# Last Mamba batch's output projection by block, attention prologue in another order, a head's sums turned at key tile 5

### What is the reference?

```python
def reference(x, ...):
    # x: (8, 1024, 256) f32
    x = _layernorm(x + mamba(x))          # d_in 512, state 16, conv 4, selective scan
    x = _layernorm(x + attention(x) + moe(x))
    return x

# mamba, the end of it
y = _selective_scan(hs, delta, A, Bm, Cm, D)
y = y * silu(res)
return y @ w_out.T                        # (1024, 512) @ (512, 256) for each batch

# attention and experts (16 heads of 16, 8 experts, top 2)
qkv = (x @ W_qkv + b_qkv).reshape(B, S, 3, 16, 16)
attn = softmax(einsum('bqhd,bkhd->bhqk', q, k) / 4)
attn_out = einsum('bhqk,bkhd->bqhd', attn, v)
gate = softmax(x @ W_gate + b_gate)       # the two largest are kept: combine
moe_out = einsum('bsef,bse->bsf', einsum('bsd,edf->bsef', x, W_experts) + b_experts, combine)
```

### Which lines change?

Three things are changed. (1) For the last Mamba batch a new `last_out(t, first, last)` gives each of the 8 token tiles a PSUM bank of its own (`LAST_OUT`), and issues the products of channel blocks 0 to 2 of tiles 0 and 1 in units 56 and 57, those of tiles 2 and 3 before the last `add`, and those of tiles 4 and 5 behind it; behind the last gate stand channel block 3 of tiles 0 to 5 and all four blocks of tiles 6 and 7. (2) In the attention prologue x1 is loaded ahead of the expert weights; ScalarE inverts the q/k scales before it squares the expert weights, and its function table is asked for early; VectorE splits the q/k weights before it scales the bias row and makes `e_scale`. (3) The sums of a head are turned (TensorE) and normalised (VectorE) at kt 5 of the next head and not at kt 6, and their place in the ring moves with them.

```diff
@@ -205,6 +205,7 @@
         WEIGHTS = 16 * (3 + 2 + 1 + QS * QN + 1 + M)
         RAW = 2
         X_ORDER = (0, 2, 3, 1)
+        LAST_OUT = (6, 7, 2, 3, 4, 5, 0, 1)
         Y, IN, XP = 0, 1, 3
         POOL_M = 1
 
@@ -441,6 +442,14 @@
                     mm = pe.matmul(ps[:, 6 + a % 2, (t % 2) * H:(t % 2 + 1) * H],
                                    yg[:, m, t * P:(t + 1) * P], w_out[:, m, :], start=(m == 0), stop=(m == M - 1))
                 if t % 2:
+                    mm.then_inc(s_o, 1)
+
+            def last_out(t, first, last):
+
+                for m in range(first, last):
+                    mm = pe.matmul(ps[:, LAST_OUT[t], 0:H],
+                                   yg[:, m, t * P:(t + 1) * P], w_out[:, m, :], start=(m == 0), stop=(m == M - 1), skip_group_check=True)
+                if last == M and t % 2:
                     mm.then_inc(s_o, 1)
 
             def x_proj(c, n, m):
@@ -559,6 +568,11 @@
                         x_proj(c, 0, 0)
                     if k == 56 and more:
                         x_proj(c, 1, 1)
+                    if k == 56 and not more:
+                        pe.wait_ge(s_sr, NB * M)
+                        pe.wait_ge(s_yg, NB * M)
+                    if k in (56, 57) and not more:
+                        last_out(k - 56, 0, M - 1)
                     if k == 58 and more:
                         x_proj(c, 2, 2)
                         x_proj(c, 3, 3)
@@ -575,12 +589,17 @@
             prologue()
             for b in range(NB):
                 units(b, b < NB - 1)
-            for grp in range(GR - 3, GR):
-                add(NB - 1, grp)
+            add(NB - 1, GR - 3)
+            add(NB - 1, GR - 2)
+            pe.wait_ge(s_z, NB * U + SZ)
+            last_out(2, 0, M - 1)
+            last_out(3, 0, M - 1)
+            add(NB - 1, GR - 1)
+            last_out(4, 0, M - 1)
+            last_out(5, 0, M - 1)
             pe.wait_ge(s_yg, NB * M + 1)
-            pe.wait_ge(s_sr, NB * M)
             for t in range(TT):
-                out_proj(NB, t)
+                last_out(t, M - 1 if t < 6 else 0, M)
 
         @block.scalar
         def _(act):
@@ -831,8 +850,12 @@
 
                 dve.wait_ge(s_xn, (b + 1) * 16)
                 dve.wait_ge(s_o, b * 4 + (a + 1))
-                to = x_nat[:, 2 * a:2 * a + 2, :].rearrange("p t h -> p (t h)")
-                dve.tensor_tensor(to, to, ps[:, 6 + a % 2, :], ALU.add).then_inc(s_r, 1)
+                to = x_nat[:, 2 * a:2 * a + 2, :]
+                if b < NB:
+                    of = ps[:, 6 + a % 2, :].rearrange("p (t h) -> p t h", t=2)
+                else:
+                    of = ps[:, LAST_OUT[2 * a]:LAST_OUT[2 * a] + 2, 0:H]
+                dve.tensor_tensor(to, to, of, ALU.add).then_inc(s_r, 1)
 
             def ln_sums(b, a):
                 for t in range(2 * a, 2 * a + 2):
@@ -1125,7 +1148,7 @@
                 USERS += [("probs", h, 2 * kt), ("probs", h, 2 * kt + 1)]
                 if kt == 3 and h < HEADS - 1:
                     USERS.append(("rows", h + 1, 0))
-                if kt == 6 and h:
+                if kt == 5 and h:
                     USERS.append(("sums", h - 1, 0))
         SLOT = {user: n for n, user in enumerate(USERS)}
 
@@ -1143,8 +1166,8 @@
             sp.dma_start(ident[:, :], d["ident"]).then_inc(s_wq, 16)
             sp.dma_start(raw_qk, d["w_qk"].rearrange("(k p) n -> p k n", p=P)).then_inc(s_wq, 16)
             sp.dma_start(b_qk[:, :], d["b_qk"]).then_inc(s_wq, 16)
+            load_x(0)
             sp.dma_start(raw_e, d["w_e"].rearrange("(k p) n -> p k n", p=P)).then_inc(s_we_in, 16)
-            load_x(0)
             sp.dma_start(raw_vg, d["w_vg"].rearrange("(k p) n -> p k n", p=P)).then_inc(s_w, 16)
             for j in range(QUARTERS):
                 sp.dma_start(b_e[j * VC:j * VC + E, :], d["b_e"]).then_inc(s_w, 16)
@@ -1404,7 +1427,7 @@
                         weigh_v(b, h, kt - LAG)
                     if turned and kt == 3:
                         turn_max(b, h + 1)
-                    if before and kt == 6:
+                    if before and kt == 5:
                         turn_o(b, h - 1)
                     for work, args in front.get(kt, ()):
                         work(b + 1, *args)
@@ -1499,6 +1522,7 @@
                 for half in range(2):
                     qk_proj(0, n, half)
                 if n == 0:
+                    pe.wait_ge(s_qs, 14)
                     for mt in range(2 * KH):
                         mm = pe.transpose(ps[:, 7, mt * P:(mt + 1) * P], b_row[:, mt * P:(mt + 1) * P], ident[:, :])
                     mm.then_inc(s_bt, 1)
@@ -1521,9 +1545,8 @@
             act.sem_inc(s_p, 2)
             act.sem_inc(s_mr, 1)
             act.sem_inc(s_o, 1)
+            act.preload_act_table(ACT.Ln)
             act.wait_ge(s_const, CONSTS)
-            act.wait_ge(s_we_in, 16)
-            act.activation(sq_e[:, :, :], raw_e.rearrange("p k (e n) -> p (k e) n", n=H), ACT.Square).then_inc(s_sqe, 1)
 
             def inv_sqrt(to, chain, done, scale):
 
@@ -1533,6 +1556,9 @@
 
             act.wait_ge(s_qs, 10)
             inv_sqrt(r_qk[:, 0, :], s_qr, 0, 2.0)
+            act.wait_ge(s_we_in, 16)
+            act.activation(sq_e[:, :, :], raw_e.rearrange("p k (e n) -> p (k e) n", n=H), ACT.Square).then_inc(s_sqe, 1)
+            act.preload_act_table(ACT.Ln)
             act.wait_ge(s_vs, 5)
             inv_sqrt(r_w[:, 0, :], s_vr, 0, 1.0)
             act.wait_ge(s_vi, 3)
@@ -1694,7 +1720,7 @@
                         add_last_expert(b)
                     if qt == 6 and not before:
                         join(b, TT - 1)
-                    if qt == 6 and before:
+                    if qt == 5 and before:
                         normalise(b, h - 1)
 
             def heads(b, more):
@@ -1858,16 +1884,18 @@
                 raw_g = raw_qk[:, k, :].rearrange("p (g c) -> p g c", c=HD)
                 dve.scalar_tensor_tensor(out=raw_g, in0=raw_g, scalar=QW_UP, in1=r_qk[:, 0, :].unsqueeze(2).broadcast_to([P, groups, HD]),
                                          op0=ALU.mult, op1=ALU.mult).then_inc(s_qs, 1)
+            dve.wait_ge(s_qs, 12)
+            dve.tensor_copy(w_qk[:, 0, :, :], raw_qk).then_inc(s_qs, 1)
+            dve.wait_ge(s_qs, 13)
+            dve.tensor_tensor(w_qk[:, 1, :, :], raw_qk, w_qk[:, 0, :, :], ALU.subtract).then_inc(s_ws, 1)
             b_g = b_row[:, :].rearrange("p (g c) -> p g c", c=HD)
             dve.scalar_tensor_tensor(out=b_g, in0=b_g, scalar=Q_UP, in1=r_qk[:, 0, :].unsqueeze(2).broadcast_to([P, groups, HD]),
                                      op0=ALU.mult, op1=ALU.mult).then_inc(s_qs, 1)
             dve.tensor_tensor(e_scale[:, :], r_qk[:, 0, 0:HEADS], r_qk[:, 0, HEADS:groups], ALU.mult).then_inc(s_qs, 1)
-            dve.wait_ge(s_qs, 14)
-            dve.tensor_copy(w_qk[:, 0, :, :], raw_qk).then_inc(s_qs, 1)
+            dve.wait_ge(s_qs, 15)
             dve.reciprocal(e_scale[:, :], e_scale[:, :]).then_inc(s_qs, 1)
             dve.wait_ge(s_qs, 16)
             dve.tensor_scalar(e_scale[:, :], e_scale[:, :], HD ** -0.5 / Q_UP ** 2, None, ALU.mult)
-            dve.tensor_tensor(w_qk[:, 1, :, :], raw_qk, w_qk[:, 0, :, :], ALU.subtract).then_inc(s_ws, 1)
             dve.wait_ge(s_w, WEIGHTS)
             dve.tensor_tensor(sq_vg, raw_vg, raw_vg, ALU.mult).then_inc(s_vs, 1)
             dve.wait_ge(s_sqe, 1)
```

### Where does the old version spend its time?

The page is one execution under the profiler, slowest core; times in us unless marked ns, Lnnn a source line. Parts: engine busy times, 40 slices in busy tenths (PEclk is TensorE's granted clock), DMA queues, the critical chain, the costliest instruction groups (busy, mean ns, idle before and its releaser), DMA issues.

```text
span 3712.8 us, 119843 instructions
## 1 busy us (share of the span) xinstructions
PE 3466.3 (93%) x52062; PEld 1576.1 (42%) x52062; DVE 3257.6 (88%) x3103; ACT 2588.5 (70%) x3896; POOL 1783.7 (48%) x1563
## 2 busy tenths in 40 slices
PE   6999999999999999999599999999999999999997
PEld 3545555554555545455332323324233232332322
DVE  6899989988999998998599797997979979799796
ACT  4665757666575766656259597695976959769598
POOL 5787878878887887888131210312103121031210
PEclk8999999999999999999799999999999999999999
DMA  4444535444453544434250602406024060240600
GB/s 114 129 125 110 147 100 138 122 127 117 107 153 99 139 119 130 122 102 130 79 83 2 92 24 37 79 2 93 23 39 77 2 91 25 38 78 2 92 13 13
DMA packets 145233, 307.76 MB, mean 83 GB/s; under 512 B 24485, under 2 KB 64069, under 8 KB 144453
## 3 DMA queue, kind: packets, MB, share of 16 engines
q1 hardware_dynamic: 144708, 300.10, 35.7%
HBM read 230.68 MB, written 35.13 MB: 72 GB/s over the span
## 4 chain that ended last, share of the span: by engine, by line
PE 21%; ACT 11%; DVE 9%; issue 9%; DMA 1%; SPq 0%; ACTq 0%; DVEq 0%; POOL 0%
ACT probs L1549 10%; PE ps L1339 7%; PE ps L1324 5%; DVE neg_max L1663 2%; PE ps L1374 2%; PE ps L1441 2%; PE ps L1285 1%; PE ps L1354 1%; PE ps L1386 1%; DVE acc L1815 1%; DVE att L1722 1%; DVE acc L1803 1%; DVE x1T L1645 1%; DVE acc L1748 1%; DVE x1T L1643 1%
## 5 line engine op out<-in xcount | busy, mean ns | idle before, releaser
L352 POOL TENSOR_TENSOR z<-z,c_rep 128x1024 f32<-128x1024 f32 x512 | 1412.5, 2770 | 330.9 <-DVE z L868 322.4
L1549 ACT ACTIVATE probs<-ps,e_scale 128x512 f32<-128x512 f32 x2048 | 1243.4, 696 | 109.9 <-PE ps L1324 108.4
L868 DVE TENSOR_TENSOR_SCAN z<-dA,ps 128x1024 f32<-128x1024 f32 x512 | 1157.9, 2278 | 132.7 <-PE ps L410 86.1
L1663 DVE TENSOR_REDUCE neg_max<-ps 128x1 f32<-128x1024 f32 x1024 | 1190.3, 1218 | 40.4 <-PE ps L1285 38.9
L710 ACT ACTIVATE dA<-rep,a_rep 128x1024 f32<-128x1024 f32 x512 | 565.6, 1142 | 219.7 <-DVE z L868 216.3
L410 PEld LDWEIGHTS ps<-diag,u_t 64*64 64x64 f32 x32768 | 532.3, 135 | 389.9 <-issue 389.4
L1324 PE MATMUL ps<-q_st,k_st 50*128 50x512 f16 x2048 | 638.8, 384 | 32.8 <-ACT probs L1549 27.8
L410 PE MATMUL ps<-diag,u_t 64*64 64x64 f32 x32768 | 599.5, 222 | 59.3 <-DVE z L868 43.6
L1339 PE MATMUL ps<-probs,v_h 128*32 128x256 f32 x8192 | 648.5, 391 | 0.6 <-ACT o_sb L1556 0.6
L1285 PE MATMUL ps<-k_st,q_st 48*128 48x512 f16 x2048 | 604.6, 383 | 7.0 <-DVE neg_max L1663 6.1
L429 PE MATMUL ps<-z,eye 128*64 128x512 f32 x2048 | 509.8, 618 | 3.1 <-POOL z L352 2.3
(11 more groups left out here) (187 smaller groups left out, 3083.9 us busy)
## 6 DMA issues: line engine op xcount, KB each, us to landing
c_rep<-c_scratch SPq DMA_DIRECT2D x512, 256.0 KB, 4.0
rep<-delta SPq DMA_DIRECT2D x128, 256.0 KB, 4.5
q_st<-qk_halves SPq DMA_DIRECT2D x192, 128.0 KB, 10.1
k_st<-qk_halves SPq DMA_DIRECT2D x192, 128.0 KB, 10.6
qk_halves<-qk_parts SPq DMA_DIRECT2D x32, 512.0 KB, 11.1
x_nat<-in_x SPq DMA_DIRECT2D x9, 1024.0 KB, 8.5
x_rows<-x_nat SPq DMA_DIRECT2D x9, 1024.0 KB, 7.2
xT<-in_xT SPq DMA_DIRECT2D x8, 1024.0 KB, 7.2
```

The lines of the kernel that those rows point to most:

```text
L352: pool.tensor_tensor(z[:, k % ZR, :], z[:, k % ZR, :], c_rep[:, slot, :], ALU.mult).then_inc(s_zc, 1)
L868: dve.tensor_tensor_scan(z[:, k % ZR, :], dA[:, k % AR, :], pair(1 + k % 2), 0.0, ALU.mult, ALU.add).then_inc(s_z, 1)
L1549: act.activation(probs[:, kt, half * HALF:(half + 1) * HALF], ps[:, ring_bank(("probs", h, 2 * kt + half)), :], ACT.Exp, scale=e_scale[:, ...
L1663: dve.tensor_reduce(neg_max[:, h % 2, qt:qt + 1], pair(qt % 2), AX.X, ALU.max, negate=True).then_inc(s_mx, 1)
```

### What were the times without the change?

| | |
|---|---|
| median of 3 runs | 3720.38 us (3707.71 to 3721.64) |
| profiled execution | 3714.56 us, span 3712.8 us |
| PE busy | 3466.3 us (93%) |
| DVE busy | 3257.6 us (88%) |
| ACT busy | 2588.5 us (70%) |
| Mamba phase | start to about 1809 us |
| attention phase | about 1809 us to the end |

### What was predicted before the run?

TensorE was taken to bound the Mamba end, VectorE's queue the prologue, with ScalarE nearly full in the heads. Savings of 6 to 7, 3 and 0 us made about 9 to 10 us: predicted 3710 us, range 3688 to 3724.

### Did it help?

Run time stayed within half a per cent, down by 0.29%.

| | before | after |
|---|---|---|
| median | 3715.27 us (19 runs) | 3701.8 us (19 runs) |
| ratio | | 0.9971, 95% interval 0.9964 to 0.9978 |
| span of the profiled execution | 3712.8 us | 3704.9 us |
| last residual addition of the Mamba phase, behind the start of the last scan | 24.10 us | 16.25 us |
| bias column copied, behind the first DMA of the attention phase | 31.3 us | 28.6 us |

The kernel is 0.29% faster, 10.8 us (3715.27 x 0.0029), with 8 to 13 us inside the interval; the two medians themselves differ by 13.5 us, the two means by 11.9. The last four rows are differences of start times in the two traces.

What follows compares the result with a forecast made beforehand.

Steps and rivals of the forecast that it cites:

- the last output projection: End of the Mamba phase: TensorE alone sets the time, and 6 to 7 us would be saved there.
- the prologue: Start of the attention phase: TensorE waits 3.36 us for x1; loading it first was taken to save 3 us.
- the heads: Attention heads, some 112 steady ones: taken as 0, between 0.1 us less and 0.1 us more a head.
- The step that was forecast: Last output projection: 14 of 32 products stay behind the gate, 6.2 us where the projection took 14.08 us.
- about 1.3 us given back: Last output projection: six more products (2.6 us) between last add and final products, of which the gate hid 1.3 us.
- The six products in units 56 and 57: Late Mamba units: work put there was expected to take a little off the projection's saving.
- x1 lands sooner: Attention prologue: x1 lands some 3 to 5 us earlier, then VectorE's queue, with its 4.41 us reduce, bounds it.
- the late exponential: Steady heads: sixth exponential starts 0.28 us late behind the 0.44 us turn; the stall was expected to move, not vanish.
- The danger named for the other side: Steady heads: kt 7 waits for VectorE's normalisation; slower needs 0.25 us more a head, about 3740 us, chance 0.07.

### Why was the prediction right, and where its reasons failed?

The prediction was 10 us less (3710 us, within 0.5%), made of 6 to 7 us from the last output projection, 3 us from the prologue and nothing from the heads. Measured were 10.8 us less, 8 to 13 us inside the interval. The 3710 us were counted from the 3720.38 us of three executions; over 19 the kernel before takes 3715.27 us and the changed one 3701.8.

**The main cause is the last output projection.** With this part alone the ratio was 0.998 (0.997 to 0.9989), 7 us of the 11. The step that was forecast: 14 products of 128x256 behind the gate (VectorE's multiplication of the last channel block, for which the projection waits) and not 32, with about 1.3 us given back by six others that the gate hides only in part. In the trace the projection work behind the last add fell from 14.08 us to 8.90 us, and TensorE no longer idles 1.32 us for the gate. VectorE, which had waited 1.98 us for TensorE ahead of each of the last three residual additions, now goes from one to the next and waits 0.96 us only before the last:

```profile
1784.91 0.69 DVE L858 TENSOR_TENSOR x_nat<-x_nat,ps 128x512 f32<-128x512 f32 x1 [2.49 <-PE ps L450]
1785.63 0.75 DVE L863 BATCH_NORM_STATS2 stats<-x_nat 128x6 f32<-128x256 f32 x2
1786.30 0.67 DVE L858 TENSOR_TENSOR x_nat<-x_nat,ps 128x512 f32<-128x512 f32 x1
...
1790.09 0.69 DVE L858 TENSOR_TENSOR x_nat<-x_nat,ps 128x512 f32<-128x512 f32 x1 [0.96 <-PE ps L450]
```

(start, us, engine, line, work: additions and statistics of the whole change). In two runs that kept the old projection, and whose clock did not fall there, the last addition came 22.2 and 22.3 us behind the last scan; with the new one it came at 16.25 us. That is 6.0 us, as forecast: 5.2 us of projection and 1.3 us of the wait, less 0.5 us by which the last add starts later behind the last scan (5.4 us, where it was 4.8), as six products now stand ahead of it. The six products in units 56 and 57 were not quite free: from the 499th scan to the last, the 512th, the eight kernels with the new projection took 36.4 to 37.2 us (36.5 with the whole change) where those two runs took 35.7 and 35.8, so 0.5 to 1.5 us was given back. From the 499th scan to the last residual addition, 5.3 us are left in the trace of the whole change, and 4.5 to 5.4 over all seven traces with the gap filled.

**What the prediction did not see is the clock.** Here are stretches around the last add: three of the kernel before (the first, at 1758 us, lies 17 us ahead of that add), then one of the kernel that leaves the gap ahead of the last add empty (stretch, its length, busy time and instructions of TensorE, its weight loads, VectorE, ScalarE and GpSimd, the granted clock, DMA share, GB/s):

```profile
1758.00:1760.00 2.00, 1.98 (x23) 1.11 (x25) 1.18 (x1) 0.95 (x1) 2.00 (x2) 0.55 0.03 8
1776.00:1778.00 2.00, 2.00 (x6) 0.24 (x2) 0.00 (x0) 0.00 (x0) 0.00 (x0) 0.50 0.00 0
```

```profile
1772.00:1779.00 7.00, 4.10 (x12) 0.69 (x8) 0.62 (x2) 0.00 (x0) 2.94 (x2) 0.76 0.00 0
```

```profile
1775.50:1780.00 4.50, 1.86 (x10) 0.49 (x8) 0.00 (x0) 0.00 (x0) 2.63 (x2) 1.00 0.00 0
```

In the profiled execution before, the granted clock was at 0.5, the level of 1.2 GHz, during most of the last add (1776 to 1778 us; 0.76 over the whole stretch), and once more behind 1758 us (0.55); just before, TensorE had waited 2.35 us and 1.37 us. The last add took 3.45 us where it takes 1.94 at the full clock. That execution lost 1.8 us in the projection (24.1 against 22.3 us) and about 1.1 us in the scans (36.9 against 35.8 us). After the change the clock stayed at its full level there (1.00 from 1750 to 1781 us). It is not shown that the change did this: two other runs with the old projection had no fall either (clock 1.00, waits of 1.30 and 1.23 us ahead of the last add), and with 2.64 us of idle time left ahead of the last add, the last row above, the add took 1.94 us at a clock of 1.00. In the eight traces with the new projection there is no such fall, in the three with the old one there is one case; that is too few to tell. The Trainium skill, TensorE: Matmul & The Clock Gate, section What's actually happening, says that the number of matmuls that run at the low level differs from run to run of one kernel. These traces agree: the same code up to there, 3.45 us for the last add in one execution and 1.94 us in two others.

**The prologue: 3 us forecast, 2.2 to 2.8 us in the traces, by the reason given but not the whole of it.** The forecast was that x1 lands sooner and VectorE's own queue then sets the time. It does: the chain that ended last goes from the landing of the q/k bias to the copy of the bias column through VectorE, but for 2.9 us of TensorE at its start. It has one more piece, 0.67 us of "issue", in which by the timeline VectorE's long reduce is still at work (1829.17 + 4.41):

```profile
1806.48 4.39 DMA b_qk<-in_b_qk
...
1815.22 1.88 PE ps L1517 x2
...
1819.49 1.14 DVE x1T L1669
1820.65 1.23 DVE x1T L1671
...
1824.27 1.21 DVE probs L1885 x2
...
1829.25 3.58 DVE sum_w L1902
1832.83 0.67 issue
1833.50 0.68 DVE sum_w L1904
1834.35 1.29 DVE qk_parts L1679
```

(start, us, what: of the whole change; the copy itself, 0.15 us at 1834.17, is too short for this view, and the last row is the work behind it). Over all the traces the bias column comes 28.5 to 29.1 us behind the first DMA of the phase in the seven with the new prologue, and 31.1 to 31.8 in the four without it. From the last residual addition to the first exponential it is 112.5 to 115.4 us against 116.1 to 118.1. What the forecast left out is that the load order alone is worth nothing. With x1 loaded first and no other change the bias column came 31.3 us behind the first DMA, as before: ScalarE squared the expert weights (3.62 us) ahead of the inversion of the q/k scales, and VectorE waited 2.55 us. There the inversion also had two table loads of 1.28 us in its way, and with the whole change one, since the first is asked for ahead of time. The Trainium skill, ScalarE: Activation LUTs, section What ACT_TABLE_LOAD costs, gives the load 1283 ns, and the trace agrees (1.28 us); the 1380 ns of drain that it adds for a switch are not seen, as from the end of one function (1819.91) to the start of the next (1821.22) there are 1.31 us in all. With the whole change the inversion is done at 1821.45, and VectorE asks for it only at 1824.19. The gain needs both moves: in the kernel before, the inversion was done at 1827.86 and VectorE came to it only at 1830.80, so ScalarE's order alone had nothing to give there.

**The heads: nothing forecast, nothing measured, by a wrong reason.** The forecast was that the late exponential (0.28 us a head) moves and does not vanish, because the turn of 0.44 us (TensorE's transposition of the sums of the head before) stands in TensorE's queue ahead of the next scores. It moved: a steady head went from 9.93 to 9.94 us, and with the turn put back to kt 6 the ratio to the kernel before was 0.997, against 0.9971 with the whole change. But the reason fails, and with it the zero came out partly by luck. With half the turn left out, the late start shrank by 0.11 us and another of 0.10 us appeared two exponentials later: head 9.94 us, and 3701.2 us against 3701.8. With half the turn at kt 6 it was the same (0.11 us off one late start, 0.11 us on the next, head 9.94 us). With the reduce ahead of VectorE's normalisation shortened as well, by 0.5 us, nothing moved. So neither the turn's length nor VectorE's normalisation sets a head's length. The danger named for the other side, that kt 7 waits for the normalised sums, shows as a wait in the profile and costs nothing: with the whole change the normalisation ends at 1944.39, and the scores of kt 7 start at 1944.69.

What does set it stays open. ScalarE's own work in a head is about 9.6 us: 16 exponentials at a start every 0.575 us are 9.2, and two short copies of its own make two starts 0.4 us later together. The 0.31 us that are left are the stall, and here the rows are alike in every version. With the sums in one of three banks, the second scores of a key tile wait for the exponential two places before; then come 0.32 us of scores, the product of v of 0.57 us from start to start, and the next scores, 0.89 us in all (1943.80 to 1944.69 with kt 5, 1950.06 to 1950.95 with kt 6 and half the turn, 1946.25 to 1947.14 with the short reduce), and 0.4 us later the next exponential can start: about 1.35 us from the end of one exponential to the start of the third behind it. Back to back ScalarE would need 3 x 0.58 - 0.70 = 1.04 us (a start every 0.58 us, 0.70 us for one). The difference, 0.31 us, is that stall (0.89 - 0.58). This fits all versions, but it was argued and not shown: the run that was to shorten the product by leaving out two of its four column blocks did not shorten it (0.62 us instead of 0.64), and the head took 9.92 us.

**The sum.** Projection 4.5 to 5.4 us and prologue 2.2 to 2.8 us are 6.7 to 8.2 us at a like clock, at or under the lower end of the 8 to 13 us measured. The clock of the profiled execution before would add about 3 us if every execution lost it; one of three traces of the old projection did, so an estimate from them is 1 us. Where the rest lies stays open. Single traces cannot place it: from the start to the 499th scan, where all eleven kernels run the same code, they took 1725.7 to 1739.4 us.

### What carries over to other kernels?

Work that closes a phase is worth splitting by its operands: what depends only on early parts (here channel blocks 0 to 2) can stand in banks of its own in the waits before, and only the products of the last part stay behind. A load that is moved forward pays only once the queues of the engines behind it are put in the same order; look there before counting the landing. And a stall read as "X stands before Y" is a guess until X is made shorter: with X halved here, the time that it gave was lost again two exponentials later.

### What did the hardware show that was not expected?

- A product of v over four column blocks of 32 took 0.64 us, and over two of them 0.62 us. The Trainium skill, TensorE: Matmul & The Clock Gate, section Part 3: Packing small matmuls, says that matmuls at different column tiles run at the same time; these rows agree.
- The granted clock fell to 0.5 just behind the start of the last add in one execution of the old projection (3.45 us for the add) and in two others not (1.94 us), with the same instructions ahead of it. With the fall at 1758 us, the profile of the kernel before is so about 3 us longer in this stretch than theirs.
